# First expert layer by 128 tokens per matmul instead of 256

**Profiler page.** The page is one execution under the profiler, slowest core; times in us unless marked ns, Lnnn a source line. Parts: engine busy times, 40 slices in busy tenths (PEclk is TensorE's granted clock), DMA queues, the critical chain, the costliest instruction groups (busy, mean ns, idle before and its releaser), DMA issues.

```text
span 569.7 us, 12130 instructions
## 1 busy us (share of the span) xinstructions
PE 501.8 (88%) x3418; PEld 468.4 (82%) x3419; DVE 347.2 (61%) x906; ACT 269.2 (47%) x574; POOL 309.2 (54%) x291
## 2 busy tenths in 40 slices
PE   0485867459999999999999999999999999999992
PEld 0474756348999999989999999999999999999992
DVE  4978787674656367455665657465747563765661
ACT  4788968122444443454434453534453454334430
POOL 3114677878933495385428742784269435824233
PEclk9999999998999999999999999999999999999997
DMA  4895544266554116326422543245323541222213
GB/s 125 257 357 187 175 171 141 97 193 164 148 117 78 21 43 192 51 36 185 75 37 37 172 65 60 37 140 89 68 37 106 116 75 21 56 42 29 28 18 39
DMA packets 41738, 58.19 MB, mean 102 GB/s; under 512 B 5504, under 2 KB 35328, under 8 KB 41568
## 3 DMA queue, kind: packets, MB, share of 16 engines
q0 software_dynamic: 18208, 35.27, 27.2%
q1 hardware_dynamic: 23168, 22.38, 14.0%
q10 hardware_dynamic: 320, 0.04, 0.0%
HBM read 32.40 MB, written 25.28 MB: 101 GB/s over the span
## 4 chain that ended last, share of the span: by engine, by line
PE 66%; DVE 8%; issue 4%; ACT 4%; POOL 2%; DMA 2%; ACTq 1%; DVEq 1%; POOLq 0%
PE ps L1223 30%; PE ps L1260 20%; PE ps L1262 10%; PE ps L1205 2%; POOL wts L533 2%; DMA out_dram<-y,dest 2%; PE ps L1152 1%; DVE hid_hi L1040 1%; PE ps L1138 1%; ACT z L587 1%; ACT hid L691 1%; DVE wts L949 1%; ACT h_t L599 1%; ACT wts L721 1%; PE ps L1160 1%
## 5 line engine op out<-in xcount | busy, mean ns | idle before, releaser
L1223 PE MATMUL ps<-hin_hi,wts 128*128 128x256 f32 x1184 | 221.6, 285 | 8.8 <-DVE hin_lo L1019 8.8
L520 POOL DMA_INDIRECT out_dram<-y,dest x74 | 123.6, 1670 | 176.9 <-ACT y L710 115.3
L1260 PE MATMUL ps<-wts,hid_hi 128*128 x592 | 209.7, 395 | 1.1 <-DVE y_raw L1062 1.1
L1223 PEld LDWEIGHTS ps<-hin_hi,wts 128*128 128x128 f32 x1184 | 186.5, 191 | 9.7 <-issue 9.3
L1223 PE MATMUL ps<-hin_lo,wts 128*128 128x256 f32 x592 | 167.3, 283 | 0.0
L1262 PE MATMUL ps<-wts,hid_lo 128*128 x592 | 165.5, 280 | 0.0
L691 ACT ACTIVATE hid<-ps,b 128x256 f32<-128x256 f32 x296 | 112.8, 488 | 82.0 <-DVE dest L1034 71.2
L1260 PEld LDWEIGHTS ps<-wts,hid_hi 128*128 128x128 f32 x592 | 111.0, 188 | 26.7 <-issue 1.5
L1223 PEld LDWEIGHTS ps<-hin_lo,wts 128*128 128x128 f32 x592 | 113.2, 191 | 0.0
L1262 PEld LDWEIGHTS ps<-wts,hid_lo 128*128 128x128 f32 x592 | 111.2, 188 | 0.0
L710 ACT ACTIVATE y<-y_raw,gate 128x256 f32<-128x256 f32 x74 | 37.7, 510 | 150.7 <-DVE y_raw L1062 150.7
(11 more groups left out here) (177 smaller groups left out, 379.3 us busy)
## 6 DMA issues: line engine op xcount, KB each, us to landing
stage<-in_L_cond_exp_w_dram POOLq DMA_DIRECT2D x14, 1024.0 KB, 8.5
got<-sent_rows SPq DMA_DIRECT2D x37, 265.0 KB, 3.2
xin<-in_x_dram SPq DMA_DIRECT2D x8, 512.0 KB, 5.4
out_dram<-xr SPq DMA_DIRECT2D x8, 512.0 KB, 3.5
sent_rows<-pad_rows SPq DMA_DIRECT2D x9, 265.0 KB, 4.8
out_dram<-y,dest POOLq DMA_INDIRECT x74, 3.8
hid<-in_L_cond_exp_w_dram POOLq DMA_DIRECT2D x1, 1024.0 KB, 8.2
first_w<-in_L_cond_exp_w_dram POOLq DMA_DIRECT2D x1, 1024.0 KB, 10.4
```

Source lines behind the costliest of these rows:

```text
L520: nc.gpsimd.indirect_dma_start(out=out, out_offset=bass.IndirectOffsetOnAxis(ap=dest[:, i, r:r + 1], axis=0), in_=y[:, i % 2, r, :], in_of ...
L1223: last = nc.tensor.matmul(hid_ps[:, k // 2, (k % 2) * ET:(k % 2 + 1) * ET], wts[:, off:off + P], part[:, i, tokens], start=(c == 0 and w = ...
L1260: nc.tensor.matmul(y_ps[r], hid_hi[:, i, tokens], w_sides[:, bass.ds(slot, 1), :, cols], start=(k == 0), stop=(k == FC - 1), skip_group_ch ...
```

**Old kernel.**

- time, median of 2: 572.01 us
- profiled execution: its time, its span: 571.41 us, 569.7 us
- TensorE matmuls busy: 501.8 us (88% of the span)
- TensorE weight loads busy: 468.4 us (82%)
- VectorE, ScalarE, GpSimd busy: 347.2, 269.2, 309.2 us
- first layer, matmuls with the high part of the tokens (L1223): 1,184, mean 285 ns, 221.6 us
- first layer, matmuls with the low part (L1223): 592, mean 283 ns, 167.3 us
- second layer (L1260, L1262): 592 and 592, 209.7 and 165.5 us
- mean granted clock of TensorE: 0.988

**Computes.**

```python
# x: 16 x 256 x 256; 4,096 tokens of 256 features
e = x.reshape(16, 256, 64, 4)                 # rotate pairs of features by theta and phi
x = stack([x0*ct + x1*st, -x0*st + x1*ct, x2*cp + x3*sp, -x2*sp + x3*cp], -1)
h = layernorm(x) * ln_g + ln_b
h = instance_norm_over_tokens(h) * gamma + beta   # gamma, beta from a small network per sample
probs = softmax(h @ router_w)                 # 8 experts
gates, idx = top_k(probs, 2); gates /= gates.sum(-1)
hid  = relu(h @ exp_w1[e] + exp_b1[e])        # 256 -> 1024, per expert
eout = hid @ exp_w2[e] + exp_b2[e]            # 1024 -> 256
return x + sum_over_chosen_e(gate_e * eout_e)
```

**Change tried.** Inside each block `k`, the loop over the two row halves `r` now lies outside the input blocks and parts. Each matmul writes 128 columns of PSUM instead of 256, from 128 tokens, with the same weights loaded anew for each half. The signals and waits around it stay as they were.

```diff
                             for k in range(FC):
                                 if later(s, 2) and k % 2 == 0:
                                     pe.wait_ge(hid_read, (t - 1) * HB + (k // 2 + 1))
-                                for c in range(DC):
-                                    tokens = slice(c * ET, (c + 1) * ET)
-                                    for w, against in ((0, (hin_hi, hin_lo)), (1, (hin_hi,))):
-                                        off = side * 2 * WE + w * WE + c * FF + k * P
-                                        for part in against:
-                                            last = nc.tensor.matmul(hid_ps[:, k // 2, (k % 2) * ET:(k % 2 + 1) * ET],
-                                                                    wts[:, off:off + P], part[:, i, tokens],
-                                                                    start=(c == 0 and w == 0 and part is hin_hi),
-                                                                    stop=(c == DC - 1 and w == 1))
+                                for r in range(ETB):
+                                    q = (k % 2) * ET + r * P
+                                    for c in range(DC):
+                                        tokens = slice(c * ET + r * P, c * ET + (r + 1) * P)
+                                        for w, against in ((0, (hin_hi, hin_lo)), (1, (hin_hi,))):
+                                            off = side * 2 * WE + w * WE + c * FF + k * P
+                                            for part in against:
+                                                last = nc.tensor.matmul(hid_ps[:, k // 2, q:q + P],
+                                                                        wts[:, off:off + P], part[:, i, tokens],
+                                                                        start=(c == 0 and w == 0 and part is hin_hi),
+                                                                        stop=(c == DC - 1 and w == 1))
                                 if k % 2 == 1:
                                     last.then_inc(l1_done, 1)
```

**Effect.** Run time went up by 51.9%.

The changed kernel takes 868.70 us (868.13 to 869.27, 2 runs) against 572.01 us: a ratio of 1.519, 95% interval 1.516 to 1.523. The profiled execution took 868.13 us with a span of 866.4 us.

The account below looks back on a forecast made before the run. TensorE was taken to bound the expert loop. The 572 us before plus 187 us for 37 first layers paced by weight loads gave about 760 us, range 725 to 850.

Parts of the forecast that it names:

- main term: First layer: weight loads pace the 128-column matmuls at 0.112 us each, 5.05 us more per tile, 187 us over 37 tiles.
- The way that was named to no loss: First layer: the load is short and hides under 128 columns; 0.059 us per matmul, 572 us; chance within 2%: 0.04.
- nothing else moves: Beyond the first layer's matmuls and loads nothing changes; VectorE, ScalarE and GpSimd have slack; no size given.
- upward case: First layer: half-empty array falls to the slow pace, 0.213 us per matmul, 20.4 us a tile, some 1,120 us.

**Why the prediction was right in its main term and wrong in its sum.**

**The main cause was named and sized well.** The largest part of the loss is the weight load, which every matmul brings along and which 128 columns no longer hide. The prediction said that a weight load of 128 four-byte columns takes about as long as streaming 256 columns, so that halving the columns leaves the time of each matmul nearly as it was and doubles the first layer: 0.112 us per matmul, 187 us in all. Measured: 0.111 us (a tile's first layer took 10.67 us instead of 5.70), over 37 tiles 37 x 4.97 = 184 us of the 296.7 us lost. With the old number of matmuls but half the columns the first layer still took 5.31 us a tile and the kernel 572.7 us; with a quarter of the columns a matmul took 0.110 us at the high clock. Columns that are missing save nothing once the load paces. That it is the load, and not a fixed cost of each matmul, rests on small matmuls ahead of the expert loop: a pair of loads took 0.50 us with 128 four-byte columns and 0.29 us with 64. The way that was named to no loss, a load that hides under 128 columns, would have given 0.059 us per matmul. The Trainium skill, "TensorE: Matmul & The Clock Gate", section "LDWEIGHTS (loading the stationary operand)", puts a load at its columns divided by 1.2, in ns, so 107 ns for 128. The trace comes near it at the high clock (0.111 us) and not at the low one (0.216 us), where the measurement decides.

**The step that failed is "nothing else moves".** The prediction changed the pace of the first layer in its sum and left everything else as it was. But the change doubles the first layer's code in TensorE's loop, once for each of two weight slots and four unrolled tiles. At each of the six backward jumps of its two loops TensorE then stood still for 3.5 to 4.9 us, ahead of and behind four transposes, and the instruction queue moved 90 packets instead of 19. Written out as straight code, the same matmuls took 771.9 us instead of 868.7: the six jumps cost 96.8 us, about 16 us each. Never-executed code that was added to the kernel before, so that its loop body grew likewise, brought pauses too (615.0 us against 572.3). On that queue the kernel before moved no packet in five turns of its loop, the changed one 40 in four turns; the straight code moved 38 in the same stretch of time without a pause. The trace doesn't show which instructions a packet brought; that the jump must wait for code that is no longer held is inferred from these runs and the packets. The Trainium skill, "Runtime: NRT & Kernel Launch", section "Instruction fetch mechanics", says that a taken branch to code outside the fetched window stalls the engine until that code is fetched, which the runs bear out: pauses at jumps of the grown body, none at those of the old body.

**The clock was treated as a risk of the array being half empty, and that was the wrong condition.** The prediction had the slow pace in all tiles as its upward case (about 1,120 us) and left it out of the sum. In the straight code 35 tiles in a row had a first layer at the pace of 10.67 us: a stream of 128 columns per load keeps the high clock. With 64 columns per load it did fall without a pause, so the risk was real, but not at the width of this change. In the loop of the changed kernel the clock fell only in the six pauses. And what makes that dear is that the same stream doesn't raise it again. After a pause the first layer ran at a granted clock of 0.50 to its end, 20.74 us, and the clock rose only in the second layer, which streams 512 and 256 columns. So one jump cost about 4.5 us of pause, 10.07 us in the first layer (20.74 - 10.67) and 0.87 us in the second (6.52 - 5.65), 15.5 us together. Read in the same way from the starts of the first layers, the six jumps cost 15.5 to 16.8 us each and 97 us in all, which agrees with the 96.8 us. With 256 columns per matmul a jump of the likewise grown body cost about 5 us: the pauses were somewhat shorter, and the clock fell at only three of the six and came back within a first layer.

**The start was left out of the sum.** The first two tiles begin at the slow pace of the stage ahead. Before the change the pace rose within 3 us of the first layer; after it, both first layers ran to their end at 0.216 us per matmul. (The profile's clock column reads 1.00 in this early stretch, but the pace is that of the stretches at 0.50.) In the straight code the third first layer starts 23.8 us later than before the change (166.56 against 142.74 us); 2 x 4.97 of that is the pace, and 14 us are left for the clock, net of waits.

The sum as measured: 184 + 97 + 14 = 295 of 296.7 us. The predicted 760 us had the first term alone, and its upper bound of 850 us left room for 90 us more, where jumps and start took 111. The straight code at 771.9 us, where the jumps are gone, lies near the predicted time.

**What to carry to other kernels.**

In this kernel a four-byte weight load of 128 columns took TensorE about 0.11 us at the high clock whether 64 or 128 columns were streamed, and a matmul of 256 columns took 0.119 us. With fewer columns, count the loads and not the columns. When a change multiplies instructions, count what it does to the code of a loop body and not only to the work: look for idle time put down to "issue" at the loop's period and for packets on the instruction queue at every turn. The packets alone are no cost: the straight code moved 75 of them and had no pause at a turn. And ask of every pause what stream follows it, since a stream paced by loads can go on at the low clock until something denser comes.

**What the runs showed of the hardware that was not expected.**

- The stream that keeps the high clock is not the stream that brings it back: matmuls of 128 columns, each with its own load, ran 35 tiles at a granted clock of 1.00, yet ran 20.7 us at the low level without raising it. With 64 columns the clock fell without any pause (mean granted clock 0.795 over the run, first layers of 6.6 and 7.4 us in place of 5.28). Why 128 columns hold it and 64 don't was not tried.
- The pace set by the loads follows the granted clock: 0.111 us per matmul at 1.00 (2.4 GHz), 0.216 us at 0.50 (1.2 GHz).
- Code that is never executed cost 41 to 43 us by standing in a loop body. About 32 us of it lay at the six backward jumps. Some pauses came in the middle of the body, ahead of the second layer (5.9 us), where the program jumps forward over the added code; whether that jump is their cause was not tried.
